# Layer norms written as scalar_tensor_tensor, and a new order of each engine's work within a stretch

## The diff under test

The last operation of each layer norm, (x - mean) * rstd, was a tensor_scalar with both as values per partition. It becomes a scalar_tensor_tensor whose second tensor is rstd repeated along the features. The calls in each engine's `stretch` get a new order, written out for three kinds of stretches: those with no mixture, with a mixture of layer 0, and with one of layer 1. The work itself and its tiles stay the same, and a wait on the routing moves into TensorE's `down`. Below are the norm and the new orders of TensorE and VectorE for both kinds with a mixture, and of ScalarE and GpSimd for the layer 1 kind; the orders that they replace stand in the functions above.

```diff
@@ POOL, stretch() @@
...
+    else:
+        if F_:
+            shift(f, 3)
+        sum_experts(m, 0)
+        if A:
+            a_rstd(a)
+        sum_experts(m, 1)
+        sum_experts(m, 2)
+        if la == 1:
+            mask_attn(a)
+        if F_:
+            f_rstd(f)
+        if A:
+            residual_bias(a, la)
+            shift(a, 0)
+            shift(a, 1)
+        sum_experts(m, 3)
+        if A:
+            shift(a, 2)
@@ ACT, stretch() @@
...
+    else:
+        if F_:
+            copy_PT(f, 2, 0)
+            copy_PT(f, 2, 1)
+        scale_experts(m, 0)
+        if F_:
+            softmax_exp(f, 3)
+        scale_experts(m, 1)
+        if F_:
+            copy_PT(f, 3, 0)
+            copy_PT(f, 3, 1)
+        scale_experts(m, 2)
+        if A:
+            a_xTcopy(a)
+        if F_:
+            f_xTcopy(f)
+        if A:
+            softmax_exp(a, 0)
+        scale_experts(m, 3)
+        if F_:
+            route_exp("n_route", ROUTE1, 3, "n_exp", NG, f - B)
+        if A:
+            softmax_exp(a, 1)
+            copy_PT(a, 0, 0)
+            copy_PT(a, 0, 1)
+            copy_PT(a, 1, 0)
+            copy_PT(a, 1, 1)
+        if F_:
+            copy_cwT(f)
+        if A:
+            softmax_exp(a, 2)
@@ PE, down() @@
+    if k == NE // 2 - 1 and f < B - 1:
+        pe.wait_ge(s["m_route"], ROUTE0 * (f + 1) + 17)
@@ PE, stretch() @@
...
+    elif lm == 0:
+        if F_:
+            attn_scores(f, 3, lf)
+        dispatch(m, 0)
+        dispatch(m, 1)
+        turn_C(m, 0)
+        if F_:
+            turn(f, 2, 0)
+            turn(f, 2, 1)
+        turn_C(m, 1)
+        if F_:
+            project(f, 1, lf)
+        if A:
+            a_xTr(a)
+        if F_:
+            weigh_values(f, 2)
+        turn_C(m, 2)
+        if F_:
+            turn(f, 3, 0)
+        turn_C(m, 3)
+        if F_:
+            project(f, 2, lf)
+        if A:
+            query(a, la)
+        if F_:
+            turn(f, 3, 1)
+        up(m, 0)
+        if A:
+            attn_scores(a, 0, la)
+        if F_:
+            weigh_values(f, 3)
+        up(m, 1)
+        if A:
+            attn_scores(a, 1, la)
+        up(m, 2)
+        if F_:
+            project(f, 3, lf)
+        up(m, 3)
+        down(m, 0)
+        if F_:
+            f_xTr(f)
+        up(m, 4)
+        if A:
+            turn(a, 0, 0)
+        if lf == 0:
+            logits0(f)
+        if A:
+            turn(a, 0, 1)
+        if lf == 1:
+            logits1(f)
+        up(m, 5)
+        down(m, 1)
+        up(m, 6)
+        down(m, 2)
+        if A:
+            attn_scores(a, 2, la)
+        up(m, 7)
+        if lf == 0:
+            positions(f)
+        if A:
+            weigh_values(a, 0)
+        down(m, 3)
+        if A:
+            turn(a, 1, 0)
+            turn(a, 1, 1)
+        combine(m, 0)
+        if A:
+            project(a, 0, la)
+        combine(m, 1)
+        if A:
+            weigh_values(a, 1)
+        if lf == 1:
+            expert_bias(f)
+    else:
+        if F_:
+            attn_scores(f, 3, lf)
+            project(f, 1, lf)
+        experts(m, 0)
+        if F_:
+            turn(f, 2, 0)
+            turn(f, 2, 1)
+            weigh_values(f, 2)
+        experts(m, 1)
+        if F_:
+            project(f, 2, lf)
+            turn(f, 3, 0)
+            turn(f, 3, 1)
+        experts(m, 2)
+        if A:
+            a_xTr(a)
+        if F_:
+            weigh_values(f, 3)
+        if A:
+            query(a, la)
+        if F_:
+            project(f, 3, lf)
+        experts(m, 3)
+        if A:
+            attn_scores(a, 0, la)
+            attn_scores(a, 1, la)
+        if F_:
+            f_xTr(f)
+            logits1(f)
+        if A:
+            turn(a, 0, 0)
+            turn(a, 0, 1)
+            attn_scores(a, 2, la)
+            weigh_values(a, 0)
+            turn(a, 1, 0)
+            turn(a, 1, 1)
+            project(a, 0, la)
+            weigh_values(a, 1)
+        if F_:
+            expert_bias(f)
@@ DVE, layer_norm() @@
-        v.tensor_scalar(xn[:, i, :], x_of(run, layer)[:, i, :], mv[:, i, 0:1], rs[:, i:i + 1],
-                        ALU.subtract, ALU.mult).then_inc(s[pre + "_xnok"], 1)
+        v.scalar_tensor_tensor(xn[:, i, :], x_of(run, layer)[:, i, :], mv[:, i, 0:1],
+                               rs[:, i:i + 1].broadcast_to([P, D]), ALU.subtract, ALU.mult)\
+            .then_inc(s[pre + "_xnok"], 1)
@@ DVE, stretch() @@
...
+    elif lm == 0:
+        if A:
+            a_stats(a, la)
+        if F_:
+            softmax_max(f, 3, lf)
+        if A:
+            a_norm(a, la)
+        if F_:
+            add_residual(f, 1, lf)
+            normalise(f, 2)
+            add_residual(f, 2, lf)
+            f_stats(f, lf, 0, NT - 1)
+        if A:
+            scale_q(a, la)
+            softmax_max(a, 0, la)
+        if F_:
+            normalise(f, 3)
+            add_residual(f, 3, lf)
+            f_stats(f, lf, NT - 1, NT)
+            f_norm(f, lf)
+        if A:
+            softmax_max(a, 1, la)
+        if lf == 0:
+            start0(f)
+            route0(f)
+        if lf == 1:
+            start1(f)
+            route1(f)
+        if A:
+            softmax_max(a, 2, la)
+        if lf == 0:
+            slots(f)
+        if A:
+            normalise(a, 0)
+            add_residual(a, 0, la)
+        add_mixture(m)
+        if A:
+            normalise(a, 1)
+        if lf == 1:
+            start_acc(f)
+    else:
+        if F_:
+            softmax_max(f, 3, lf)
+            add_residual(f, 1, lf)
+        weigh_experts(m, 0)
+        if A:
+            a_stats(a, la)
+        if F_:
+            normalise(f, 2)
+        weigh_experts(m, 1)
+        if F_:
+            add_residual(f, 2, lf)
+        if A:
+            a_norm(a, la)
+        weigh_experts(m, 2)
+        if F_:
+            f_stats(f, lf, 0, NT - 1)
+            normalise(f, 3)
+        if A:
+            scale_q(a, la)
+        if F_:
+            add_residual(f, 3, lf)
+            f_stats(f, lf, NT - 1, NT)
+        weigh_experts(m, 3)
+        if A:
+            softmax_max(a, 0, la)
+        if F_:
+            f_norm(f, lf)
+        if A:
+            softmax_max(a, 1, la)
+        if F_:
+            start1(f)
+            route1(f)
+        if A:
+            softmax_max(a, 2, la)
+            normalise(a, 0)
+            add_residual(a, 0, la)
+            normalise(a, 1)
+        if F_:
+            start_acc(f)
```

More of the change, by code:

```diff
@@ L432, in stretch @@
[L432 to L439, removed]
+                if lm is None:
+                    if A:
+                        a_rstd(a)
+                    if F_:
+                        shift(f, 3)
+                    if la == 0:
+                        mask_out(a, 0)
+                        block_keys(a, 0, "k_kb")
+                    if F_:
[3 more added lines that the diff above has]
+                    if lf == 0:
+                        split_x(f)
+                    if la == 0:
+                        mask_out(a, 1)
+                    if A:
[3 more added lines that the diff above has]
+                    if lf == 0:
+                        combine_weights(f, 0)
+                        combine_weights(f, 1)
+                        block_keys(f, 1, "k_kb1")
+                elif lm == 0:
+                    if la == 0:
+                        block_keys(a, 0, "k_kb")
+                    if A:
+                        a_rstd(a)
+                    combine_weights(m, 2)
+                    if F_:
+                        shift(f, 3)
+                    if la == 0:
+                        mask_out(a, 0)
+                    if la == 1:
+                        mask_attn(a)
+                    combine_weights(m, 3)
+                    if A:
+                        shift(a, 0)
+                    if F_:
+                        f_rstd(f)
+                    if A:
+                        shift(a, 1)
+                        residual_bias(a, la)
+                    if la == 0:
+                        mask_out(a, 1)
+                    if lf == 0:
+                        split_x(f)
+                    if A:
+                        shift(a, 2)
+                    if lf == 0:
+                        combine_weights(f, 0)
+                        block_keys(f, 1, "k_kb1")
+                        combine_weights(f, 1)
+                else:
+                    if F_:
+                        shift(f, 3)
+                    sum_experts(m, 0)
+                    if A:
+                        a_rstd(a)
+                    sum_experts(m, 1)
+                    sum_experts(m, 2)
+                    if la == 1:
+                        mask_attn(a)
+                    if F_:
+                        f_rstd(f)
+                    if A:
+                        residual_bias(a, la)
+                        shift(a, 0)
+                        shift(a, 1)
+                    sum_experts(m, 3)
+                    if A:
```

(124 more changed lines are left out.)

163 lines of the change are left out of this document (22 added, 141 removed).

## The program it belongs to

```python
x = x + L0_xattn(layernorm(x), ctx, ctx, bias0, mask, ...)       # softmax(qk/sqrt(8) + bias, masked) v, Wo
x = x + L0_ffn(layernorm(x), w_router, wi, wo)                   # top 2 of 8, gelu(x wi) wo, capacity 64
x = x + L1_xattn(layernorm(x), ctx, ctx, pad, attn_mask, ...)    # the same attention with an added mask
x = x + L1_ffn(layernorm(x), gate_w, gate_b, expert_w, expert_b) # top 2 of 10, sum_e w_e (x W_e + b_e)

def layernorm(x, eps=1e-05):
    return (x - mean(x)) / sqrt(var(x) + eps)                    # over the 128 features
```

## Where the time went without the edit

| | before |
|---|---|
| time, median of 2 runs | 467.78 us (467.4 to 468.16) |
| profiled execution, its own time | 469.95 us |
| its span in the trace | 468.2 us |
| granted clock of TensorE, mean | 0.876 |
| busy: TensorE, VectorE, ScalarE, GpSimd | 362.2, 282.4, 184.1, 188.6 us |

### One profiled run, no edit

The page is one execution under the profiler, slowest core; times in us unless marked ns, Lnnn a source line. Parts: engine busy times, 40 slices in busy tenths (PEclk is TensorE's granted clock), DMA queues, the critical chain, the costliest instruction groups (busy, mean ns, idle before and its releaser), DMA issues.

```text
span 468.2 us, 8832 instructions
## 1 busy us (share of the span) xinstructions
PE 362.2 (77%) x3633; PEld 265.8 (57%) x3633; DVE 282.4 (60%) x629; ACT 184.1 (39%) x325; POOL 188.6 (40%) x211
## 2 busy tenths in 40 slices
PE   4966766778879989898889989787766796588273
PEld 3952544465768767786768767675344444355121
DVE  0234475688458746767567756727875677746632
ACT  2000432315484366646473466624331343224112
POOL 9022442628252644445260624215451347212314
PEclk9999988569998999999978999998956796669658
DMA  4991440404031130000000000000000000000000
GB/s 121 261 375 56 115 116 3 116 0 116 2 86 32 26 91 1 1 3 1 1 1 1 2 1 1 1 1 2 2 22 1 0 2 19 6 1 0 24 1 22
DMA packets 26363, 19.15 MB, mean 41 GB/s; under 512 B 1909, under 2 KB 24275, under 8 KB 26323
## 3 DMA queue, kind: packets, MB, share of 16 engines
q1 hardware_dynamic: 26163, 18.56, 13.5%
q0 software_dynamic: 160, 0.02, 0.2%
HBM read 17.53 MB, written 1.05 MB: 40 GB/s over the span
## 4 chain that ended last, share of the span: by engine, by line
PE 45%; DVE 30%; ACT 8%; issue 8%; POOL 7%; SPq 1%; DMA 0%; POOLq 0%; DVEq 0%; ACTq 0%
PE PB L740 7%; DVE SC L1100 7%; PE SP L721 6%; PE HBK L822 5%; PE EBK L834 4%; PE HBK L842 3%; PE HBK L884 3%; DVE f_xn L1052 3%; DVE mx L1102 3%; DVE rc L1108 3%; PE EBK L884 2%; PE SP L702 2%; PE PB L746 2%; ACT PT L497 2%; POOL f_rs L308 2%
## 5 line engine op out<-in xcount | busy, mean ns | idle before, releaser
L351 POOL TENSOR_TENSOR SC<-SC,mx 128x1232 f32<-128x1232 f32 x32 | 71.9, 2247 | 129.2 <-DVE mx L1102 129.2
L721 PE MATMUL SP<-ident,SC 128*128 128x128 f32 x320 | 54.1, 312 | 25.8 <-DVE SC L1100 22.3
L497 ACT COPY PT<-SP 128x512 f32<-128x512 f32 (+1 forms) x96 | 46.5, 520 | 64.5 <-PE SP L721 64.5
L721 PEld LDWEIGHTS SP<-ident,SC 128*128 128x128 f32 x320 | 43.4, 164 | 33.8 <-issue 28.5
L489 ACT ACTIVATE SC<-SC 128x1232 f32<-128x1232 f32 x32 | 39.5, 1235 | 45.1 <-POOL SC L351 45.1
L702 PE MATMUL SP<-KB,qT 32*128 32x308 f32 x256 | 33.8, 569 | 18.1 <-ACT PT L497 15.1
L1102 DVE TENSOR_REDUCE mx<-SC 128x16 f32<-128x1232 f32 x32 | 46.0, 1436 | 1.1
L1108 DVE RECIPROCAL rc<-PB 128x128 f32<-128x128 f32 x32 | 30.5, 952 | 20.9 <-PE PB L740 20.7
L822 PE MATMUL HBK<-ein,wi_s 128*128 128x128 f32 x256 | 38.1, 295 | 0.0
L822 PEld LDWEIGHTS HBK<-ein,wi_s 128*128 128x128 f32 x256 | 33.8, 203 | 7.4 <-issue 5.3
L395 POOL TENSOR_TENSOR shared<-Dm,r_p 128x512 f32<-128x512 bf16 x16 | 20.1, 1267 | 38.4 <-DVE Dm L1170 36.2
(11 more groups left out here) (175 smaller groups left out, 647.4 us busy)
## 6 DMA issues: line engine op xcount, KB each, us to landing
BI<-in_fside_Bx16xSxS SPq DMA_DIRECT2D x8, 1232.0 KB, 6.2
wi_s<-in_L_ffn_wi SPq DMA_DIRECT2D x1, 2048.0 KB, 9.3
X<-in_x SPq DMA_DIRECT2D x4, 256.0 KB, 3.6
out<-acc SPq DMA_DIRECT2D x4, 256.0 KB, 2.1
MI<-in_mask_BxSxS_ik SPq DMA_DIRECT2D x8, 77.0 KB, 6.5
ew_s<-in_L_ffn_expert_w SPq DMA_DIRECT2D x1, 512.0 KB, 4.8
ctxn<-in_ctx SPq DMA_DIRECT2D x1, 154.0 KB
am<-in_fside_SxS SPq DMA_DIRECT2D x1, 154.0 KB, 2.7
```

The costliest lines, as they stand in the source:

```text
L351: g.tensor_tensor(S4, S4, m4, ALU.subtract).then_inc(s["shifted"], 1)
L497: sc.copy(PT[:, c0:c1, :].rearrange("p c t -> p (c t)"), SP[:, n, 0:(c1 - c0) * P]).then_inc(s["PTs"], 1)
L721: last = te.transpose(SP[:, n, (c - c0) * P:(c - c0 + 1) * P], SC[i % 2][:, c * P:(c + 1) * P], ident[:])
```

## Timing with the edit

Change in run time: -6.2%.

| | before | changed |
|---|---|---|
| time, median | 468.01 us (464.54 to 470.65, 10 runs) | 441.84 us (435.92 to 446.19, 11 runs) |
| ratio, 95% interval | | 0.938 (0.933 to 0.943) |
| profiled execution, its own time; span | 469.95; 468.2 us | 439.59; 437.8 us |
| granted clock of TensorE, mean | 0.876 | 0.912 |
| busy: TensorE, VectorE, ScalarE, GpSimd | 362.2, 282.4, 184.1, 188.6 us | 345.5, 294.1, 182.2, 189.0 us |

The ratio compares fast runs alone, while the medians hold all runs; 0.938 of 467.8 us is 439 us, 29 us less.

A forecast was written before the change was run, and what follows sets the result against it. No engine bounds the whole; TensorE is busiest with layer 0, and round trips between engines set the end in layer 1. The sum was 467.8 - 8 - 3 - 4 = 453 us, range 441 to 465.

The forecast's parts named there:

- Step one: Layer norm's last operation: scalar_tensor_tensor, if not held by GpSimd, saves 8 us at f_xn and 3 us at a_xn.
- Step two: Layer 1 mixture stretches: experts fill TensorE's 13 us idle, but ScalarE's second exponential precedes copies to PT; counted as nothing.
- The feared delay: New orders put later-tile work ahead of needed copies and transpositions: 2 to 3 us in six stretches, ending at 470 us.
- Step three: Layer 0 mixture stretches: dispatch and first transposition of C fill TensorE's wait for the bias addition; 1 us each, 4 us.

## Review

### Why the prediction was wrong

**The main cause of the gain.** The new orders, not the norm. With the new orders and the old norm the kernel took 439.9 us, as the changed one (441.8); with the new norm and the old orders 470.7 us, beside 470.6 for the kernel before. A fixed mark in the traces (VectorE's maximum for a run's fourth score tile, once per stretch) shows where: the part from the first stretch with a mixture of layer 1 to the end took 149.7 us before and 131.9 in the changed kernel. With the new orders in the layer 1 stretches alone, and everything else as before, it took 131.1 us; with the old orders put back there alone, 150.0 us. A full layer 1 stretch goes from 49 to 42.4 us by it.

**Step one, the norm: 11 us, measured none that shows.** The prediction read from the trace that the norm's tensor_scalar stood behind a GpSimd operation (3.81 us instead of 1.4), which is right, and took 349 ns for the new form from a scalar_tensor_tensor elsewhere in the kernel. That is the step that failed: it said "if that form isn't held", and the form is held. The 64 norm operations are busy for 40.5 us before and 40.2 us after, one of them up to 2.3 us beside GpSimd's subtraction of 2.25 us. Taken from the first mark to the end, the two pairs of traces that differ in the form alone differ by 1.7 and 2.3 us, no more than traces with equal orders do. The operation that gave the price reads one input from PSUM; the norm reads both from SBUF, x and the repeated rstd. The trace before had a warning: among the small routing operations, the subtraction r_l, with two inputs in SBUF, took 0.88 us beside GpSimd's subtraction, and its neighbours of that size 0.20:

```profile
396.34 2.25 POOL L351 TENSOR_TENSOR SC<-SC,mx 128x1232 f32<-128x1232 f32 x1
...
397.30 0.20 DVE L1186 TENSOR_TENSOR r_p<-MB,gb_s 128x40 f32<-128x40 f32 x1 [2.17 <-PE MB L853]
...
397.76 0.88 DVE L1122 TENSOR_TENSOR r_l<-r_p,r_m 128x40 f32<-128x40 f32 x1
```

The Trainium skill, page "SBUF — State Buffer", section "Who interferes with whom", says that a VectorE instruction with two SBUF inputs contends with a GpSimd instruction that reads SBUF, and one with at most one SBUF input, outside the two-port modes, doesn't. By that rule the new form would be held as the old one was, and the traces agree: 4.72 us for four norm operations while GpSimd ran four of its own, 1.50 us for four with an input in PSUM beside the same subtraction.

**Step two, layer 1: "I count nothing", measured 18 to 19 us.** The prediction saw 13 us of idle TensorE in a stretch and the experts placed in the waits, but set the gain to nothing because ScalarE's second exponential comes ahead of the first copies to PT, and it didn't look at VectorE. This is the second step that failed. VectorE was idle for 14.8 us of 49.3 and now for 5.0 of 42.5. The old order gave it the next run's first score tile, and after that the end of the fourth tile (normalisation, residual, statistics, last expert, norm), so that the second score tile waited behind all of it: 10.0 us between the two additions, and VectorE was busy for 9.6 of them. The new order does most of that work ahead of the first tile, in time in which VectorE stood waiting for the experts and the query: 5.9 us between them, while the way to the first tile grew by 0.7 us in one stretch and 1.8 in the other. With that one placement put back on TensorE and VectorE, the stretch took 46.1 us in place of 42.5. That is 7.2 of the 13.4 us that the two full stretches gained. The feared delay, the second exponential ahead of the first copies to PT, cost nothing that shows: from the second score tile to the third it took 11.5 us and now 10.7. Which moves give the other 6 us of these two stretches, and the 4.5 us of the last two, which have no next run, wasn't separated.

**The granted clock.** In the last window of a full layer 1 stretch, from the third score tile to the fourth, the time fell from 11.6 to 9.0 us, and TensorE's granted clock rose from 0.71 to 0.98. Before it, in the changed kernel, TensorE had been busy for 15.6 of 17.0 us at 1.00 and then for 1.6 of 5.9 at 0.78, and the window between had 0.50. The clock doesn't explain the 9.0 us by itself: in four traces with these orders the window took 9.0 us at any mean clock from 0.86 to 0.98. A fall to 1.2 GHz in the middle of it does show. With the routing logits and one pair of transpositions back in their old places, one execution has the window at 9.4 us where the weighing of the values ran at 2.4 GHz, and at 12.7 us where it ran at 1.2 GHz. Another run of that kernel took 439.6 us, no longer than the changed kernel, so whether this placement costs anything as a rule is open, and so is how much of the 2.6 us the order gives without the clock.

**Step three, layer 0: 4 us for four stretches, measured about 8.** The changed kernel's own trace gives 10.7 us for these four, but traces with equal orders differ by up to 4.7 us there; over eight traces, three with the old orders and five with the new, it is 7.6. In the first three of the stretches it is 2.7 us, near the predicted 1 us each; the fourth, where the next run's attention is already that of layer 1, gives 4.8. The mechanism, dispatch and transpositions in TensorE's waits, wasn't tried by itself.

The sum was 15 us and the measurement 26 to 29, at the edge of the range or past it. The direction held, but that the number came near the range is luck: 11 of the 15 us forecast came from a term that shows nothing, and it stood in for part of the 18 to 19 us of layer 1 that were counted as none.

### What to carry to other kernels

Price a new order by the idle time of every engine on the loop, not of the busiest one alone: list, between two fixed marks, which work of the pacing engine stands behind a wait that it could fill. When the price of an instruction form is taken from another line, compare where its inputs lie, since VectorE's operations with both inputs in SBUF were held by GpSimd (up to 2.3 us for one of 0.34), and those with one in PSUM were not. And compare traces from mark to mark: it took out 6 us of start-up that would have flattered two of the experiments. Even then, compare several traces before a gain of a few us is put down to a change: the first four stretches, with the same orders, took from 194.3 to 198.7 us.

### What the runs showed of the hardware

The start differs between executions of the same setup code. TensorE's products for the values, timeline of the changed kernel:

```profile
13.48 2.34 PE L720 MATMUL SP<-WT,shared 128*128 128x64 f32 x10
15.61 2.34 PE L720 MATMUL HBK<-WT,shared 128*128 128x64 f32 x10
```

and with the scores put back ahead, where the setup is the same:

```profile
13.03 1.28 PE L720 MATMUL SP<-WT,shared 128*128 128x64 f32 x10
14.15 1.28 PE L720 MATMUL HBK<-WT,shared 128*128 128x64 f32 x10
```

The first score tile came at 42.9 us in one and at 36.3 in the other. The rate of these products about doubles, while the granted clock in the records is 1.00 in both from 10 to 15 us; before that TensorE had done the same work in both (2.70 and 2.72 us busy from 5 to 10 us). What decides it isn't shown. With the old orders put back in layer 1 the start was 2 us early. One run of the kernel before took 462.4 us among six of 468 to 471, a gap of the same size; no trace of it was kept.
